# A router's high and low parts in one stationary tile, in a gated cross-attention and mixture block

### What does this kernel compute?

```python
q = jnp.einsum('bsd,rd->bsr', x, Wq_w)          # 2048 tokens, 512 features -> 16
scores = jnp.einsum('bsr,er->bse', q, keys)     # 16 -> 64 experts
top_vals, top_idx = jax.lax.top_k(scores, 16)
top_w = jax.nn.softmax(top_vals, axis=-1)
gate = jnp.sum(jax.nn.one_hot(top_idx, 64) * top_w[..., None], axis=-2)
z = jnp.einsum('bsd,nd->bsn', x, A_w)           # 512 -> 64 experts x 8
out = jnp.einsum('bsn,on->bso', z * gate, B_w) * 2
```

### What does the change do?

The router's high part is written to columns 0 to 15 of the stationary tile and its low part to columns 16 to 31 of the same tile. Two matmuls per chunk (with the tokens' high part and with their low part) then give 32 rows, high products in 16 and low products in 16. The keys stand twice in SBUF, and the keys' product, now over 32 rows, adds the two. Only the 16 columns that are used are loaded for the router, and one more small load brings the second copy of the keys.

```diff
-        keys_sb = sb("keys_sb", [ROUTER, EXPERTS])
+        keys_sb = sb("keys_sb", [2 * ROUTER, EXPERTS])
...
-        router_raw = raw[:, 0, 0:EC * P].rearrange("p (c n) -> p c n", c=EC)
-        router_hi, router_lo = wkv_hi[:, 0, :, :], wkv_lo[:, 0, :, :]
-        route = k_rot[0:ROUTER, 0:GROUP]
+        router_raw = raw[:, 0, 0:EC * ROUTER].rearrange("p (c n) -> p c n", c=EC)
+        router = wkv_hi[:, 0, :, :]
+        router_hi, router_lo = router[:, :, 0:ROUTER], router[:, :, ROUTER:2 * ROUTER]
+        route = k_rot[0:2 * ROUTER, 0:GROUP]
...
-                    sp.dma_start(router_raw, router_t).then_inc(router_landed, 16)
+                    sp.dma_start(router_raw, router_t[:, :, 0:ROUTER]).then_inc(router_landed, 16)
...
-                nc.scalar.copy(route, proj_ps[2][0:ROUTER, :]).then_inc(route_copied, 1)
+                nc.scalar.copy(route, proj_ps[2][0:2 * ROUTER, :]).then_inc(route_copied, 1)
...
-            act.dma_start(keys_sb[:, :], keys_t).then_inc(small_landed, 16)
+            for part in range(2):
+                act.dma_start(keys_sb[part * ROUTER:(part + 1) * ROUTER, :], keys_t).then_inc(small_landed, 16)
...
-                three_products(proj_ps[2][:, :], [
-                    (router_hi[:, c, :], router_lo[:, c, :], x_hi[:, c, cols], x_lo[:, c, cols])
-                    for c in range(EC)]).then_inc(route_done, 1)
+                for c in range(EC):
+                    nc.tensor.matmul(proj_ps[2][:, :], router[:, c, :], x_hi[:, c, cols], start=c == 0, stop=False)
+                    done = nc.tensor.matmul(proj_ps[2][:, :], router[:, c, :], x_lo[:, c, cols],
+                                            start=False, stop=c == EC - 1)
+                done.then_inc(route_done, 1)
...
-            pe.wait_ge(small_landed, 32)
+            pe.wait_ge(small_landed, 48)
```

### Where does the old version spend its time?

The page is one execution under the profiler, slowest core; times in us unless marked ns, Lnnn a source line. Parts: engine busy times, 40 slices in busy tenths (PEclk is TensorE's granted clock), DMA queues, the critical chain, the costliest instruction groups (busy, mean ns, idle before and its releaser), DMA issues.

```text
span 1200.3 us, 22283 instructions
## 1 busy us (share of the span) xinstructions
PE 1174.3 (98%) x7668; PEld 956.8 (80%) x7668; DVE 892.8 (74%) x1693; ACT 434.8 (36%) x688; POOL 468.1 (39%) x278
## 2 busy tenths in 40 slices
PE   5999999999999999999999999999999999999998
PEld 4788888888888888877888888888888888878887
DVE  7878777777777787668777787777777777776653
ACT  4543324343333434344433434342334334431110
POOL 5552435344343434366343434242535344520000
PEclk9999999999999999999999999999999999999999
DMA  7421222222222222132112222222222222110001
GB/s 247 156 63 33 73 55 56 71 55 53 68 54 69 54 53 57 58 101 88 43 42 70 55 53 57 50 68 54 72 55 55 56 68 52 38 49 18 36 35 53
DMA packets 155867, 76.29 MB, mean 64 GB/s; under 512 B 139056, under 2 KB 139184, under 8 KB 155696
## 3 DMA queue, kind: packets, MB, share of 16 engines
q1 hardware_dynamic: 120032, 69.07, 20.0%
q10 hardware_dynamic: 35024, 4.54, 2.2%
q0 software_dynamic: 768, 2.10, 0.5%
HBM read 55.92 MB, written 4.19 MB: 50 GB/s over the span
## 4 chain that ended last, share of the span: by engine, by line
PE 89%; DVE 4%; POOL 2%; issue 1%; SPq 1%; ACT 1%; DMA 1%; DVEq 0%; ACTq 0%
PE proj_ps L1165 16%; PE proj_ps L1167 14%; PE proj_ps L1166 14%; PE y_ps L1165 10%; PE y_ps L1167 10%; PE y_ps L1166 10%; PE attn_ps L1431 5%; PE soft_ps L1350 5%; SPq L351 1%; PE attn_ps L1181 1%; POOL swapped L496 1%; DVE norm L820 1%; PE soft_ps L1300 1%; DMA resid<-x_dram 1%; DVE x_lo L825 1%
## 5 line engine op out<-in xcount | busy, mean ns | idle before, releaser
L496 POOL TENSOR_TENSOR swapped<-swapped,sin_t 128x512 f32<-128x512 f32 x160 | 234.0, 1464 | 534.0 <-ACT swapped L633 534.0
L1165 PE MATMUL proj_ps<-x_hi,wq_hi 128*128 128x512 f32 x512 | 207.4, 405 | 0.6 <-issue 0.3
L1165 PE MATMUL y_ps<-wo_hi,o_hi 128*128 128x512 f32 x512 | 200.7, 392 | 2.9 <-DVE resid L893 1.5
L1167 PE MATMUL proj_ps<-x_hi,wq_lo 128*128 128x512 f32 x512 | 200.3, 391 | 0.0
L1166 PE MATMUL proj_ps<-x_lo,wq_hi 128*128 128x512 f32 x512 | 199.5, 390 | 0.0
L1167 PE MATMUL y_ps<-wo_hi,o_lo 128*128 128x512 f32 x512 | 199.4, 389 | 0.0
L1166 PE MATMUL y_ps<-wo_lo,o_hi 128*128 128x512 f32 x512 | 199.2, 389 | 0.0
L728 ACT CAST o_hi<-attn_ps 128x512 fp32r<-128x512 f32 x128 | 68.7, 589 | 303.2 <-PE attn_ps L1431 303.2
L893 DVE SCALAR_TENSOR_TENSOR resid<-y_ps,gate_gain,resid 128x512 f32<-128x512 f32 x128 | 95.3, 745 | 75.3 <-PE y_ps L1167 75.3
L632 ACT COPY swapped<-proj_ps 64x512 f32<-64x512 f32 x160 | 93.4, 583 | 139.6 <-PE proj_ps L1167 136.6
L860 DVE TENSOR_TENSOR q_rot<-proj_ps,swapped 128x512 f32<-128x512 f32 x128 | 88.3, 690 | 44.3 <-DVE proj_ps L844 25.2
(11 more groups left out here) (132 smaller groups left out, 1873.1 us busy)
## 6 DMA issues: line engine op xcount, KB each, us to landing
raw<-wo_dram SPq DMA_DIRECT2D x32, 512.0 KB, 3.4
raw<-wq_dram SPq DMA_DIRECT2D x30, 512.0 KB, 3.3
raw<-wkv_dram SPq DMA_DIRECT2D x15, 512.0 KB, 3.4
v_tok<-straight SPq DMA_DIRECT2D x372, 16.0 KB
prob_t<-straight SPq DMA_DIRECT2D x336, 16.0 KB, 1.8
raw<-ctx_t_dram SPq DMA_DIRECT2D x8, 512.0 KB, 5.5
out_dram<-q_rot SPq DMA_DIRECT2D x16, 256.0 KB, 2.0
prob_t<-straight ACTq DMA_DIRECT2D x240, 16.0 KB, 1.9
```

Source lines behind the costliest of these rows:

```text
L496: nc.gpsimd.tensor_tensor(swapped[:, u % 2, :], swapped[:, u % 2, :], sin_t[:, g * GROUP:(g + 1) * GROUP], ALU.mult).then_inc(sin_done, 1)
L1165: nc.tensor.matmul(ps, l_hi, r_hi, start=begin and i == 0, stop=False)
L1167: done = nc.tensor.matmul(ps, l_lo, r_hi, start=False, stop=end and i == len(parts) - 1)
```

### How fast was the old version?

| | |
|---|---|
| time, median of 3 | 1201.81 us |
| profiled execution: own time, span | 1202.24 us, 1200.3 us |
| TensorE matmuls busy | 1174.3 us (98%), 7668 matmuls |
| TensorE weight loads busy | 956.8 us (80%) |
| VectorE busy | 892.8 us (74%) |
| ScalarE busy | 434.8 us (36%) |
| GpSimd busy | 468.1 us (39%) |
| granted TensorE clock | 1.00 |
| chain that ended last | PE 89%, DVE 4%, POOL 2%, others 1% or less |

### What was predicted before the run?

The prediction took TensorE to bound the kernel in the router groups. Its terms, 3.7 + 0.8 - 0.1 = 4.4 us, taken from 1201.8 gave 1197.4; it predicted 1197.3 us, range 1195.2 to 1199.9.

### Faster or slower?

The kernel needs nearly the same time, 0.42% less.

The change takes 1196.34 us (median of 5 runs, 1195.95 to 1197.53) against 1202.26 us of the kernel before, run beside it (median of 5 runs, 1199.35 to 1202.39). The medians differ by 5.9 us. The ratio, which is that of the two means (1196.54 and 1201.62 us), is 0.9958, 95% interval 0.9943 to 0.9972: faster by 0.42%, or 5.1 us, with 3.4 to 6.9 us inside the interval. The means differ less than the medians because one run of the kernel before took 1199.35 us and the other four 1201.81 or more.

The account below looks back on a forecast made before the run.

Parts of the forecast that it names:

- 16 matmuls on TensorE's unbroken sequence: Router groups: 8 matmuls of 512 columns instead of 12 in each of four groups, 0.23 us each, 3.7 us saved.
- The router's load: Load and cast ahead of TensorE's 1.26 us wait: cast saves some 0.5 us, load neutral to 0.5; 0.8 us counted.
- The way to slower: Router's load in 64-byte pieces lands 6 us later, engines stand behind it, time 1204 us; slower given 0.02.
- Zero for the keys' product and the copy: Keys' product 32 rows deep instead of 16, copy ahead 32 partitions instead of 16: same column counts, no cost.
- The added load hidden at the opening: One more small load at the start costs nothing, as TensorE's first transposes wait for VectorE until 14.29 us.
- What is given back: Router groups: with less TensorE work between, VectorE's gate steps could end a covered wait; 0.1 us deducted, 0.3 at most.

### Why was the prediction right, and where a term was off?

The kernel was predicted at 1197.3 us, from 1201.8 (the sum itself gives 1197.4), and took 1196.34, beside 1202.26 for the kernel before: 5.9 us by the medians, 5.1 by the means, where the sum said 4.4. The traces, from the router's load to the end, bear the sum out: 4.51 us.

**The main cause: 16 matmuls on TensorE's unbroken sequence.** The prediction said that each of the router's matmuls costs its full 0.23 us, because TensorE is busy for all of the time there and stands on the chain, so that four groups of 8 in place of 12 save 3.7 us. This held. The lines it read the 0.23 us from were those of the bottleneck product at 1096.80 us, behind the second router group, not of the group; the price came out the same because the group's own matmuls, at 1090.92 us, also cost 0.23 each. The four groups take 11.04 us of TensorE in the trace before (2.88 and three times 2.72) and 7.42 after (1.96, 1.84, 1.81, 1.81), 3.62 less. With the eight matmuls alone, and the router's load and cast left in full width, the kernel took 1197.77 us against 1201.41, 3.6 us less.

**The router's load: right way, the term was too small.** The prediction followed a wait of 1.26 us of TensorE back through VectorE's addition and multiplication and ScalarE's lifting to a cast that stood waiting for the router's load, and counted 0.8 us: 0.5 for the cast, 0 to 0.5 for the load. The wait fell by 0.97 us, to 0.29. The cast gave 0.37 (0.62 to 0.25 us), less than an eighth of its elements suggests; the load gave 0.61 (2.94 to 2.33 us from issue to cast), more than the 0.5 allowed at best, although it is now in 64-byte pieces. In the other traces the full load took 2.95 and 3.08 us to the cast and the small one 2.30 and 2.37. From the load's issue to the moment TensorE goes on, the three kernels with the full load took 6.29 to 6.43 us and the three with the small one 5.28 to 5.34, about 1.0 less. The way to slower that was put up against it, a load in 64-byte pieces that lands 6 us later, didn't come about. With the smaller load alone the kernel took 1200.41 us against 1201.41, 1.0 us less, and the wait was 0.25 us. The Trainium skill, in "ScalarE: Activation LUTs", section "What ACT_TABLE_LOAD costs", gives an ACTIVATE with immediate scale and bias 186 ns and 0.833 ns per element of a row. An estimate from it, taking the cast as such an instruction, is 613 ns for 512 columns and 239 ns for 64, and the trace agrees with its 0.62 and 0.25 us.

**Zero for the keys' product and the copy.** Twice the rows and the same columns: the copy took 0.58 us with 16 partitions and 0.57 with 32 (medians of four), the eight matmul records of a group's keys' product 1.10 us in both. This held.

**The added load hidden at the opening.** Held: with the second keys' load alone the kernel took 1201.21 us against 1201.41, ratio 0.9998 with an interval of 0.9989 to 1.0007.

**What is given back.** 0.1 us was taken off the sum, with 0.3 at most, for waits that a shorter TensorE stretch would lay open, and they were looked for at VectorE's gate steps. 0.1 us did open, at another place: the first matmul of the product from experts back to features (`expand`) behind the second router group costs 0.33 us in place of 0.23. What it waited for the profile doesn't say. TensorE's waits for VectorE's normalised tiles stayed at 0.8 us. From the router's load to the end the trace lost 4.51 us, which is 3.62 + 0.98 - 0.1. The sum of 4.4 came so near because its matmuls were a little too dear (3.7) and its load too cheap (0.8); that is in part luck.

**What was not foreseen: the baseline and the opening.** The profiled execution of the change is 6.0 us shorter, not 4.5. The other 1.49 us were there before the router's load was issued, 1.28 of them by the first scores, and no edit was found to cause them. With one keys' load at the opening the first scores came at 32.42, 32.73, 33.34 and 33.75 us (the last is the kernel before), with two at 32.47 and 32.64; but the second load alone, in timed runs, changed nothing. What goes with it is the moment from which TensorE has its full clock: in the trace's record this was 20.13 us in the kernel before and 19.79 in the change with one keys' load, and 16.83 to 17.93 in the other four, whose scores started earliest. The profiled execution of before was thus one with a late opening. The comparison by timed runs, 5.1 us with 3.4 to 6.9 in its interval, contains 4.5 us without it; whether the rest is chance of the opening in those runs isn't settled, as they have no traces. Beside another series of the kernel before, at 1201.41 us, the change with one keys' load was 4.2 us faster.

### What carries over to other kernels?

Where a few output columns leave most of a stationary tile empty, put the high and low parts of a split operand side by side: the number of passes over the moving operand falls from three to two, and the product that follows joins the parts for nothing if it has rows to spare. The two passes also add the product of the two low parts, which the three leave out. On an engine that never waits, a removed instruction is worth its distance in a row (0.23 us), not its recorded duration (0.39 us). And look at what else an edit makes smaller: the narrower load, seemingly beside the point, was a fifth of the gain (1.0 of 4.5 us) because ScalarE, which works in its order, stood waiting for it.

### What did the runs show of the hardware?

The first matmuls of 512 columns in a row stand 0.43 us apart and later ones 0.23 us, and the moment of the step differs from execution to execution. In the kernel before (timeline of the opening, 512 columns each) it comes after 19.02 us:

```profile
18.59 0.63 PE L1166 MATMUL proj_ps<-c_lo,wkv_hi 128*128 128x512 f32 x1
19.02 0.63 PE L1167 MATMUL proj_ps<-c_hi,wkv_lo 128*128 128x512 f32 x1
...
20.46 0.40 PE L1166 MATMUL proj_ps<-c_lo,wkv_hi 128*128 128x512 f32 x1
20.70 0.40 PE L1167 MATMUL proj_ps<-c_hi,wkv_lo 128*128 128x512 f32 x1
```

With the eight matmuls alone, the same place is already in the short distance at 18.15 us, although TensorE started 0.11 us later (14.40):

```profile
16.57 0.63 PE L1169 MATMUL proj_ps<-c_lo,wkv_hi 128*128 128x512 f32 x1
16.99 0.63 PE L1170 MATMUL proj_ps<-c_hi,wkv_lo 128*128 128x512 f32 x1
...
18.15 0.40 PE L1169 MATMUL proj_ps<-c_lo,wkv_hi 128*128 128x512 f32 x1
18.39 0.40 PE L1170 MATMUL proj_ps<-c_hi,wkv_lo 128*128 128x512 f32 x1
```

The table by stretch gives a clock of 1.00 here too, but it counts time without an entry as full clock. The record itself has no entry before 20.13 us in the kernel before and before 17.53 us with the eight matmuls alone; there each begins, at full clock (2.4 GHz), and there the distance steps from 0.43 to 0.23 us. TensorE had then been at work for 5.84 and 3.13 us. The Trainium skill, in "TensorE: Matmul & The Clock Gate", section "Wait — 56ns, not 53.3ns?", gives 426.7 ns from start to start for 512 columns at the 1.2 GHz level and 215.7 ns at 2.4 GHz. The trace agrees at the first with 0.43 us. At the second it shows 0.23 us, somewhat more, and the measurement decides. From TensorE's first instruction to the first scores it is 18.3 us in three of the six kernels and 18.7 to 19.5 in the others; the kernel before and the change with one keys' load, at 19.5, are those where six such matmuls are slow. The two times go together: 18.3 us to the first scores stand with 2.73 to 3.13 us from TensorE's start to the full clock, 18.7 with 4.19, and 19.5 with 5.84 and 5.97. TensorE's own start varied by 0.66 us with the landing of the first tokens, which VectorE takes up before it (its second pair of statistics began at 7.67 us in the change, 8.22 before and 8.33 with the eight matmuls alone). Together the opening moves a single execution of this kernel by up to 1.3 us, as much as the smaller part of this change.
